# Blocks of routed rows filled across groups, and second-layer rows added to their tokens by scatter

## The chip, the cores and the metric

The kernel runs on 1 core of one Trainium2 chip. The metric is the device time of one launch in microseconds.

## What is computed

A graph attention layer over 6250 nodes and 100000 edges, then a mixture of experts on every node, each with a residual:

```
x = x + gnn(layernorm(x))      # attention over edges (4 heads of 64), layer norm, PReLU
z = layernorm(x)               # [6250, 256]
logits = z @ Wg + bg + bias    # 8 experts, the best two of each token
w = softmax(top2(logits))
h = relu(z @ W1[e] + b1[e])    # 256 -> 512, for each of the token's two experts
x = x + sum over the two of w * (h @ W2[e] + b2[e])    # 512 -> 256
```

Both expert layers are computed in float32 quality, each product from a high and a low part (three matmuls for one). Only the two chosen experts of a token are computed, so its row is sent to two places of a table sorted by expert.

## The kernel before

The nodes are 49 tiles of 128. A first part makes the tables of the attention, a second (the edge part, L558 to L886) walks 98 groups of 1024 edges: eight indirect gathers each on GpSimd (POOL, L648), weights on VectorE, sums per node by matmul. It ends at 1151 us of the span. The change touches the third part, the experts (L889 on), and a few loads of the second.

The third part works on 7 **groups** of 7 tiles (`TG`, `GRP`). For a group, VectorE and ScalarE scale the sums, add the bias, normalise, apply gain, bias and PReLU and add x (`scale_sums`, `add_bias`, `row_stats`, `row_root`, `affine`, `negative_part`, `positive_part`, `add_x`), normalise again (`second_norm`, into `xn2`), and find the two experts of every token (`columns` and `gate` on TensorE, `choose_first`, `choose_second`, `shares`), its rank among the rows of its expert (`ranks` on TensorE) and so its row in the sorted table (`places`). `store_x1` writes the tokens to memory. From group 2 on x is added by a DMA from POOL with an add into SBUF (`add_x` of POOL, L1115).

`scatter` (L1123, POOL) sends each tile by two indirect DMAs of 128 rows to `x_sorted`. Groups are joined to four **chunks** of 1, 2, 3 and 1 groups (`CHUNK_GROUPS`), each with its own table. The last group of a chunk makes the chunk's `block_table`: which expert each **block** of 128 rows belongs to, and its first row. A chunk has 2 * 7 * groups + 7 blocks, as each of the 8 experts can end in a part of a block, padded by `fill_pads`: 21 + 35 + 49 + 21 = 126 blocks.

A block is loaded by SP (`load_block`, two buffers), transposed (`x_columns`, L1608), split in high and low parts (`x_high` on ScalarE, `x_low` on VectorE, L1460), multiplied (`first_layer`, L1622 to L1624), transposed again (`hidden_columns`), split (`hidden_high`, `hidden_low`), multiplied again (`second_layer`, opened by the bias matmul of L1641), copied out of PSUM by ScalarE (`y_out_of_bank`, L1217) and stored by SP to `y_sorted` (`store_block`).

When a chunk's blocks are done, `gather` (L1141, POOL) fetches a tile's two rows per token from `y_sorted`, `load_x1` its tokens, `merge` (L1475, L1477, VectorE) adds them with the weights, `store_sum` writes the result. `rows_in_order` turns a token's row in `x_sorted` into its row in `y_sorted` first.

Every engine runs one list of **steps** (`for n in range(STEPS)`). Block b belongs to step 34 + b (`BLK0`); in it TensorE does the first layer of block b + 2, transposes block b + 3 and does the second layer of b. Group g starts its preparation at step `START[g]`, with fixed offsets for its stages; `MERGE_STEP` and `ORDER_STEP` place the merges. Steps have no barrier: engines wait on semaphores, in order of their lists.

Of the kernel before, what the change touches and what calls it, by code (L numbers as in the profile page):

```python
# [14 lines left out]
P = 128  # L15
# [28 lines left out]
CHUNK_GROUPS = (1, 2, 3, 1)  # L44
CHUNKS3 = len(CHUNK_GROUPS)
FIRST_GROUP = [sum(CHUNK_GROUPS[:k]) for k in range(CHUNKS3)]
LAST_GROUP = [f + n - 1 for f, n in zip(FIRST_GROUP, CHUNK_GROUPS)]
CHUNK_OF_GROUP = [k for k, n in enumerate(CHUNK_GROUPS) for _ in range(n)]
KBLK = [2 * TG * n + NX - 1 for n in CHUNK_GROUPS]
BASE = [sum(KBLK[:k]) for k in range(CHUNKS3)]  # L50
NBLK = sum(KBLK)
REGION = [(TG * n + 1) * P for n in CHUNK_GROUPS]
ROWS3 = [NX * r + NX * P for r in REGION]
XB = 2
START = [0, 18, 27, 36, 45, 54, 63]
BLK0 = START[0] + 34
MERGE_STEP = ([BLK0 + KBLK[0] + 3 + 3 * k for k in range(TG)] + [BLK0 + BASE[2] + 3 + 3 * k for k in range(2 * TG)]
              + [BLK0 + BASE[3] + 2 + 6 * k // 7 for k in range(3 * TG)] + [BLK0 + NBLK + 4 + k for k in range(TG)])
ORDER_STEP = [36, 60, 62, 88, 89, 90, 95]
STEPS = BLK0 + NBLK + TG + 8  # L60
assert not any(START[g] + 19 < n < START[g] + 24 for n in ORDER_STEP for g in range(GRP))
assert all(ORDER_STEP[g] > START[g] + 27 and ORDER_STEP[g] > START[LAST_GROUP[CHUNK_OF_GROUP[g]]] + 24 for g in range(GRP))

assert TILES % CH == 0 and NSUP % SLOTS == 2 and GRP * TG == TILES == TG * sum(CHUNK_GROUPS)
# [30 lines left out]
def build_program(nc, x, src_idx, dst_part, dst_row, W_src, W_dst, att_src, att_dst, bias, ln_gamma, ln_beta,  # L95
# [21 lines left out]
    x1_dram = nc.dram_tensor("x1_dram", [NP_, D], F32).ap()  # L117
    x1_tiles = x1_dram.rearrange("(t p) d -> p t d", p=P)
    x_sorted = [nc.dram_tensor(f"x_sorted{k}", [ROWS3[k], D], F32).ap() for k in range(CHUNKS3)]
    y_sorted = [nc.dram_tensor(f"y_sorted{k}", [KBLK[k] * P, D], F32).ap() for k in range(CHUNKS3)]  # L120
# [6 lines left out]
    with ExitStack() as whole:  # L127
# [34 lines left out]
        zero_out = sem("zero_out")  # L162

        with ExitStack() as edge_ctx:
# [41 lines left out]
            with ExitStack() as c:  # L206
                xs = nc.alloc_sbuf_tensor_at("xs", [P, TILES, D], F32, offset=region)
                hs = sb("hs", [P, 2 * CH, ROW], F32, c)
                a_tab = sb("a_tab", [P, TILES, 2 * HEADS], F32, c)
                xn = sb("xn", [P, CH, D], F32, c)  # L210
# [347 lines left out]
            with ExitStack() as c:  # L558
# [45 lines left out]
                def _(sp):  # L604
# [25 lines left out]
                    for s in range(NSUP - SLOTS - 2, NSUP - 2):  # L630
# [9 lines left out]
                    sp.wait_ge(w2_out, 32 * TURNS)  # L640

                @block.gpsimd
                def _(pool):
# [1075 lines left out]
```

## Time and profile before

| | |
|---|---|
| median of 3 runs | 1908.81 us (1907.15 to 1922.82) |
| the profiled execution | 1909.89 us, its span 1908.2 us |
| TensorE busy in the span | 1366.2 us (72%) |
| VectorE, ScalarE, POOL busy | 1142.6, 401.4, 984.1 us |
| third part | from 1151 us to the end |
| first and last second layer of a block | 1258.0 and 1875.4 us |

A row of the timeline gives start, duration, engine, line, operation and what it writes and reads, and in brackets the idle time of the engine before it with what ended it. Waits are summed by who waited for whom. The granted clock (PEclk) is the share of 2.4 GHz that TensorE was given. The landing time of a DMA runs from its issue.

### The profile page before, as it was taken

The page shows a single profiled execution, that of the slowest core. Times are in us where ns is not written, and L with a number is a line of the kernel's source. Part 1 is how long each engine was busy: PE and PEld are TensorE (multiplying, and loading weights), DVE is VectorE, ACT ScalarE, POOL GpSimd, SP SyncE. Part 2 cuts the span into 40 slices and gives each one's busy share as a digit, 9 for nine tenths or more (in the row PEclk, how much of TensorE's full clock was granted, in tenths as well). Part 3 has the DMA queues.
Part 4 walks back from the last instruction along what each step waited for, and adds up shares of the span by engine and source line. Part 5 has one row for each costly group of instructions (what it writes and reads, how often), then busy time and mean ns, then how long its engine had stood idle before and what let it go on. Part 6 is the DMA issues. An engine that isn't in the chain of part 4 may idle for free. (4 is left out here: it accounts for less than half of the span.)

```text
span 1908.2 us, 31591 instructions
## 1 busy us (share of the span) xinstructions
PE 1366.2 (72%) x7624; PEld 1093.2 (57%) x7625; DVE 1142.6 (60%) x2526; ACT 401.4 (21%) x1118; POOL 984.1 (52%) x1007
## 2 busy tenths in 40 slices
PE   0845567666677678788887881178688886999993
PEld 0733445455455556666666671167576775888872
DVE  7656545656566666666677675767478633433353
ACT  0730000000000000000000000245254433444441
POOL 0027777777777777777777740404215525110252
PEclk9976778778887878888998895589799988999996
DMA  6246555555555555555555538534345534432374
GB/s 197 78 156 196 149 145 161 159 149 138 155 161 154 145 150 162 161 151 140 157 162 154 135 103 294 169 78 137 119 125 149 154 111 134 124 107 92 117 214 137
DMA packets 182889, 280.22 MB, mean 147 GB/s; under 512 B 41008, under 2 KB 129329, under 8 KB 181832
## 3 DMA queue, kind: packets, MB, share of 16 engines
q0 software_dynamic: 51600, 134.71, 26.7%
q1 hardware_dynamic: 114642, 115.78, 19.2%
q10 hardware_dynamic: 16486, 28.08, 4.6%
q14 instruction: 120, 0.98, 0.2%
q8 instruction: 41, 0.67, 0.1%
HBM read 212.27 MB, written 70.48 MB: 148 GB/s over the span
## 5 line engine op out<-in xcount | busy, mean ns | idle before, releaser
L648 POOL DMA_INDIRECT msg<-h_src_table,idx x784 | 758.3, 967 | 247.3 <-issue 247.3
L868 PE MATMUL ps_agg<-msg,sel_e 128*128 128x260 f32 x2336 | 652.9, 445 | 70.1 <-DVE sel_e L766 70.1
L868 PEld LDWEIGHTS ps_agg<-msg,sel_e 128*128 128x128 f32 x2336 | 516.7, 225 | 185.2 <-DVE sel_e L766 88.6
L1123 POOL DMA_INDIRECT x_sorted<-xn,slot_i x98 | 112.8, 1151 | 228.2 <-DVE slot_i L1391 200.5
L742 DVE TENSOR_TENSOR msg<-msg,ps_w 128x2048 f32<-128x2048 f32 x98 | 223.4, 2280 | 0.3 <-ACT ps_w L658 0.3
L658 ACT ACTIVATE ps_w<-score 128x32 f32<-128x32 f32 x98 | 19.7, 201 | 903.2 <-DVE score L736 903.2
L766 DVE SCALAR_TENSOR_TENSOR sel_e<-ps_col,block_base,dst_f 128x1024 f32<-128x1024 f32 x146 | 187.2, 1282 | 35.9 <-issue 35.9
L1141 POOL DMA_INDIRECT S<-y_sorted,slot_i x84 | 80.0, 952 | 220.3 <-DMA y_sorted<-yb 132.5
L845 PE MATMUL ps_tab<-node_parts,sel_n 128*128 x1168 | 51.5, 177 | 193.2 <-DVE sel_n L709 185.4
L709 DVE TENSOR_SCALAR sel_n<-row_b,node_id 128x1024 bf16<-128x1024 int16 x146 | 70.0, 504 | 184.9 <-issue 179.1
L1460 DVE TENSOR_TENSOR xTl<-ps_x,xTh 128x256 fp32r<-128x256 f32 x126 | 53.2, 422 | 187.2 <-ACT xTh L1211 185.7
L845 PEld LDWEIGHTS ps_tab<-node_parts,sel_n 128*128 128x128 bf16 x1168 | 38.9, 98 | 210.4 <-issue 207.2
L1646 PE MATMUL ps_y<-w2h,hh 128*128 x504 | 158.5, 314 | 0.0
L1647 PE MATMUL ps_y<-w2l,hh 128*128 x504 | 144.1, 286 | 0.0
L1648 PE MATMUL ps_y<-w2h,hl 128*128 x504 | 143.9, 285 | 0.0
L1468 DVE TENSOR_TENSOR hl<-ps_t,hh 128x256 fp32r<-128x256 f32 x252 | 95.1, 419 | 69.6 <-ACT hh L1224 69.6
L1622 PE MATMUL ps_h<-w1h,xTh 128*128 x252 | 105.7, 419 | 15.9 <-DVE xTl L1460 14.7
L1646 PEld LDWEIGHTS ps_y<-w2h,hh 128*128 128x128 f32 x504 | 97.9, 194 | 16.0 <-issue 2.0
L1624 PE MATMUL ps_h<-w1h,xTl 128*128 x252 | 101.9, 404 | 0.0
L1623 PE MATMUL ps_h<-w1l,xTh 128*128 x252 | 101.5, 403 | 0.0
L1647 PEld LDWEIGHTS ps_y<-w2l,hh 128*128 128x128 f32 x504 | 98.5, 195 | 0.0
L1648 PEld LDWEIGHTS ps_y<-w2h,hl 128*128 128x128 f32 x504 | 98.4, 195 | 0.0
(200 smaller groups left out, 1789.8 us busy)
## 6 DMA issues: line engine op xcount, KB each, us to landing
row_b<-dst SPq DMA_DIRECT2D x98, 256.0 KB, 4.1
xb<-x_sorted SPq DMA_DIRECT2D x126, 128.0 KB, 2.2
y_sorted<-yb SPq DMA_DIRECT2D x126, 128.0 KB
msg<-h_src_table,idx POOLq DMA_INDIRECT x784
h<-in_W ACTq DMA_DIRECT2D x32, 256.0 KB, 3.4
w_dram<-w2s SPq DMA_DIRECT2D x32, 256.0 KB
h_src_table<-hs SPq DMA_DIRECT2D x7, 910.0 KB, 4.3
xs<-in_x SPq DMA_DIRECT2D x7, 896.0 KB, 5.7
```

Source lines behind the costliest of these rows:

```text
L648: nc.gpsimd.indirect_dma_start(out=msg[:, u, r, :], out_offset=None, in_=table, in_offset=bass.IndirectOffsetOnAxis(ap=idx[:, u, r:r + 1], ...
L742: nc.vector.tensor_tensor(h4, h4, ps_w[:, u % 2, 0:ET * HEADS].rearrange("p (r h) -> p r h", h=HEADS).unsqueeze(3) .to_broadcast([P, ET, H ...
L766: nc.vector.scalar_tensor_tensor(out=sel_e[:, slot, :, :], in0=ps_col[:, 0:P].unsqueeze(1).to_broadcast([P, ET, P]), scalar=block_base[:, ...
L868: m = nc.tensor.matmul(ps_agg[:, slot, 0:ROW], sel_e[:, slot, r, :], msg[:, u, r, :], start=r == 0, stop=r == ET - 1)
L1123: nc.gpsimd.indirect_dma_start(out=x_sorted[cc], out_offset=bass.IndirectOffsetOnAxis(ap=slot_i[:, q, t:t + 1], axis=0), in_=xn2[:, g % 2, ...
L1468: nc.vector.tensor_tensor(hl[:, b % 2, part], ps_t[:, v, 0:D], hh[:, b % 2, part].bitcast(F32), ALU.subtract).then_inc(hl_ready, 1)
L1622: nc.tensor.matmul(ps_h[:], high, w1h[:, e, k, :], start=k == 0, stop=False)
L1623: nc.tensor.matmul(ps_h[:], high, w1l[:, e, k, :], start=False, stop=False)
L1624: i = nc.tensor.matmul(ps_h[:], low, w1h[:, e, k, :], start=False, stop=k == KD - 1)
L1646: nc.tensor.matmul(ps_y[:, 0:D], high, w2h[:, e, m, :], start=False, stop=False)
L1647: nc.tensor.matmul(ps_y[:, 0:D], high, w2l[:, e, m, :], start=False, stop=False)
L1648: i = nc.tensor.matmul(ps_y[:, 0:D], low, w2h[:, e, m, :], start=False, stop=m == KH - 1)
```

## The change

1. There is one table `x_sorted` for all groups, and a block is computed in the stage of the group that fills it. Rows of an expert that don't fill a block stay for the next group's stage. `done` counts the blocks already taken, and only the last group pads. Stages have 7, then five times 14, then 28 blocks: 105.
2. A row is 258 wide: the token's 256 values, its weight (`shares` writes it) and its token number (`name_tokens`). `y_out_of_bank` multiplies by the weight. `add_block` (POOL) adds the block's 128 rows to the tokens in `acc_dram` by an indirect DMA with an add, and waits for the previous add to land first. `store_x1` has put x1 there. Pad rows name a row behind the tokens.
3. At the end `copy_out` copies `acc_dram` to the output, in 14 DMAs from SP and ScalarE's queue. `gather`, `merge`, `rows_in_order`, `y_sorted`, `store_block`, `load_x1` and `store_sum` are gone.
4. The block buffers are eight for two (`xb`) and four for two (`yb`). Blocks start at step 31. The stages of each group stand in a table `AT`; groups 3 to 6 are 14 steps apart.
5. `vec` and x of groups 0 and 1 lie where the last three gather buffers of the edge part were, and are loaded at its end. Some buffers share the place with others of earlier parts. The stores of the sums move from ScalarE's queue to SP's, and the four 1 MB fills of pad rows at the start of the edge part are gone.

The diff, cut to its core:

```diff
-KBLK = [2 * TG * n + NX - 1 for n in CHUNK_GROUPS]
+REGION = (TILES + 1) * P
+XW = D + 2
+KBLK = [2 * TG - NX + 1] + [2 * TG] * (GRP - 2) + [2 * TG + 2 * NX - 2]
-XB = 2
-START = [0, 18, 27, 36, 45, 54, 63]
-BLK0 = START[0] + 34
+XB, YB = 8, 4
+BLK0 = 31
+AT = [dict(scale=0, bias=1, stats=2, stats_b=3, root=4, norm=5, gamma=6, beta=7, neg=8, pos=9, add=10, columns=11,
+           again=12, again_b=13, root2=14, second=15, first_expert=16, second_expert=17, shares=18, places=19),
+      dict(scale=5, bias=5, stats=15, stats_b=15, root=20, norm=20, gamma=21, beta=22, neg=23, pos=24, add=25, columns=26,
+           again=26, again_b=27, root2=28, second=29, first_expert=31, second_expert=32, shares=33, places=34),
+      dict(scale=20, bias=20, stats=29, stats_b=30, root=33, norm=33, gamma=34, beta=34, neg=35, pos=35, add=35, columns=38,
+           again=38, again_b=39, root2=39, second=40, first_expert=42, second_expert=43, shares=44, places=45)]
+for begin in (36, 50, 64, 78):
+    AT.append(dict(scale=begin, bias=begin + 1, stats=begin + 2, stats_b=begin + 3, root=begin + 4, norm=begin + 5, gamma=begin + 7,
+                   beta=begin + 8, neg=begin + 9, pos=begin + 10, add=begin + 10, columns=begin + 13, again=begin + 13, again_b=begin + 14,
+                   root2=begin + 15, second=begin + 16, first_expert=begin + 18, second_expert=begin + 19, shares=begin + 20,
+                   places=begin + 21))
...
+                    sp.wait_ge(w2_out, 32 * TURNS)
+                    sp.wait_ge(msg_used, NSUP + 2)
+                    for k, v in enumerate((bias, ln_gamma, ln_beta, prelu_w)):
+                        sp.dma_start(vec[:, k, :], v.partition_broadcast(P)).then_inc(vec_in, 16)
+                    for g in range(DIRECT):
+                        sp.wait_ge(msg_used, NSUP + 3 + g)
+                        sp.dma_start(x_first[g][:], x_tiles[:, g * TG:(g + 1) * TG, :]).then_inc(x3_in[g], 16)
...
+            def copy_out(engine, half):
+
+                engine.wait_ge(added, 16 * NBLK)
+                for g in range(GRP):
+                    lo = g * TG * P + half * (TG * P // 2)
+                    rows = slice(lo, lo + TG * P // 2)
+                    engine.dma_start(out[rows, :].rearrange("(a b) d -> a (b d)", b=4), acc_dram[rows, :].rearrange("(a b) d -> a (b d)", b=4)).then_inc(copied, 16)
...
                 def load_block(b):
+                    g, k = stage_of(b)
+                    if b == 0:
+                        sp.wait_ge(pads_out, 32)
                     if k == 0:
+                        sp.wait_ge(scattered, 32 * TG * (g + 1))
+                        sp.wait_ge(table_ready, g + 1)
+                        if g == GRP - 1:
+                            sp.wait_ge(pads_out, 16 * (NX + 2))
                     if b >= XB:
-                        sp.wait_ge(xT_done, b - XB + 1)
+                        sp.wait_ge(added, 16 * (b - XB + 1))
...
+                    if b is not None and b + 5 < NBLK:
+                        load_block(b + 5)
+                copy_out(sp, 0)
...
+                def add_block(b):
+                    g, k = stage_of(b)
+                    pool.wait_ge(y_ready, b + 1)
+                    if k == 0:
+                        x1_stored(pool, g)
+                    if b:
+                        pool.wait_ge(added, 16 * b)
+                    nc.gpsimd.indirect_dma_start(
+                        out=acc_dram, out_offset=bass.IndirectOffsetOnAxis(ap=xb[:, b % XB, D + 1:XW].bitcast(I32), axis=0),
+                        in_=yb[:, b % YB, :], in_offset=None, compute_op=ALU.add).then_inc(added, 16)
 
                 for n in range(STEPS):
+                    b = block_of(n - 1)
+                    if b is not None:
+                        add_block(b)
+                    for g in groups_at(n, "shares"):
+                        name_tokens(g)
+                    for part in range(5):
+                        for g in groups_at(n - part, "places"):
+                            each = 3 if g >= DIRECT else TG
+                            for k in range(each * part, min(each * part + each, 2 * TG)):
+                                scatter(g, k)
+                    for g in groups_at(n, "add"):
+                        if g >= DIRECT:
+                            add_x(g)
...
-                    if b >= 2:
-                        act.wait_ge(y_out[b % 2], 16 * (b // 2))
-                    nc.scalar.copy(yb[:, b % 2, :], ps_y[:, 0:D]).then_inc(y_ready, 1)
+                    if b >= YB:
+                        act.wait_ge(added, 16 * (b - YB + 1))
+                    nc.scalar.activation(yb[:, b % YB, :], ps_y[:, 0:D], ACT.Identity, scale=xb[:, b % XB, D:D + 1]).then_inc(y_ready, 1)
```

## Rows read from the trace of the kernel before

**Rows 1.** The page, its first part: busy time, share, instructions of TensorE.
```profile
PE 1366.2 (72%) x7624; PEld 1093.2 (57%) x7625; DVE 1142.6 (60%) x2526; ACT 401.4 (21%) x1118; POOL 984.1 (52%) x1007
```

**Rows 2.** Windows: stretch, length; busy PE, PEld, DVE, ACT, POOL; PEclk, DMA share, GB/s.
```profile
1258.00:1565.00 307.00, 248.66 (x1544) 207.61 (x1543) 203.93 (x668) 137.15 (x365) 108.14 (x89) 0.90 0.46 131
1602.00:1803.00 201.00, 200.87 (x1301) 169.71 (x1300) 77.89 (x208) 97.70 (x261) 32.01 (x34) 1.00 0.36 108
```

**Rows 3.** The matmul that opens a second layer: timeline of two blocks; all 126.
```profile
1656.59 0.28 PE L1641 MATMUL ps_y<-bias_rows,ones 3*128 x1
1660.44 0.28 PE L1641 MATMUL ps_y<-bias_rows,ones 3*128 x1
...
L1641 PE MATMUL ps_y<-bias_rows,ones x126: 275/278/390, 1258.0 to 1875.4; 3*128 x126
```

**Rows 4.** Waits of TensorE from 1242 to 1880: total, times, longest us.
```profile
PE ps_x L1608 <- DMA xb<-x_sorted: 53.7, 14, 14.8
PE ps_h L1622 <- DVE xTl L1460: 14.7, 10, 2.5
```

**Rows 5.** Timeline: first and last of group 2's fourteen scatters; the transpose behind them.
```profile
1355.26 1.04 POOL L1123 DMA_INDIRECT x_sorted<-xn,slot_i  x1 [24.34 <-DVE slot_i L1391]
...
1371.76 0.96 POOL L1123 DMA_INDIRECT x_sorted<-xn,slot_i  x1 [0.30 <-issue]
...
1376.86 0.69 PE L1608 MATMUL ps_x<-ident,xb 128*128 128x128 f32 x2 [12.75 <-DMA xb<-x_sorted]
```

**Rows 6.** Timeline from the start of the third part to the first block.
```profile
1161.82 0.18 DVE L1282 TENSOR_SCALAR rden<-acc 128x28 f32<-128x28 f32 x1 [7.95 <-DMA vec<-in_prelu_w]
...
1199.66 0.22 DVE L1357 TENSOR_TENSOR logit<-ps_g,rstd 128x56 f32<-128x56 f32 x1 [1.83 <-PE ps_g L1586]
...
1211.73 0.17 DVE L1391 TENSOR_SCALAR slot_i<-slot_f 128x14 int32<-128x14 f32 x1
...
1212.20 1.02 POOL L1123 DMA_INDIRECT x_sorted<-xn,slot_i  x1 [60.91 <-DVE slot_i L1391]
...
1232.58 2.03 DVE L1341 TENSOR_TENSOR S<-S,X 128x1792 f32<-128x1792 f32 x1 [1.94 <-DMA X<-in_x]
1232.85 2.61 POOL L1123 DMA_INDIRECT x_sorted<-xn,slot_i  x1 [0.30 <-issue]
...
1235.76 0.97 POOL L1123 DMA_INDIRECT x_sorted<-xn,slot_i  x1 [0.30 <-issue]
...
1242.37 0.66 PE L1608 MATMUL ps_x<-ident,xb 128*128 128x128 f32 x2 [6.59 <-DMA xb<-x_sorted]
```

**Rows 7.** Groups of POOL's instructions in the third part: busy us, mean ns; idle before.
```profile
L1123 POOL DMA_INDIRECT x_sorted<-xn,slot_i x98 | 112.8, 1151 | 228.2 <-DVE slot_i L1391 200.5 <-issue 27.7
L1115 POOL DMA_DIRECT2D S<-in_x x5 | 8.9, 1779 | 72.6 <-DVE S L1335 72.6
```

**Rows 8.** DMA issues: count, KB each, median us to landing.
```profile
xb<-x_sorted SPq DMA_DIRECT2D x126, 128.0 KB, 2.2
x_dram<-S SPq DMA_DIRECT2D x7, 896.0 KB, 4.5
S<-in_x POOLq DMA_DIRECT2D x5, 896.0 KB, 9.1
x_sorted<-in_x SPq DMA_DIRECT2D x4, 1024.0 KB, 14.3
x_sorted<-xn,slot_i POOLq DMA_INDIRECT x98, 2.5
```

**Rows 9.** Windows (columns as in rows 2): a plain load; the DMA with an add.
```profile
1399.50:1401.50 2.00, 0.00 (x0) 0.00 (x0) 1.88 (x1) 0.00 (x0) 1.75 (x1) 0.98 1.08 377
1405.50:1407.50 2.00, 2.00 (x9) 1.90 (x9) 1.54 (x8) 0.37 (x1) 0.00 (x0) 0.50 1.24 200
```

**Rows 10.** Timeline of the end: the last group's first gather, the last merge.
```profile
1881.48 0.94 POOL L1141 DMA_INDIRECT S<-y_sorted,slot_i  x1 [21.71 <-DMA y_sorted<-yb]
...
1901.48 0.48 DVE L1477 SCALAR_TENSOR_TENSOR S<-S,wts 128x256 f32<-128x256 f32 x1
```

More of the change, by code:

```diff
@@ new lines @@
+for begin in (36, 50, 64, 78):
[3 more added lines that the diff above has]
+                   places=begin + 21))
+STEPS = BLK0 + NBLK + 2
+assert all(AT[g]["places"] <= BLK0 + BASE[g] - 4 for g in range(GRP))
@@ new lines, in load_block @@
+                    row = table_value(sp, row_reg, g, k, 1, NX * REGION + NX * P - P)
+                    sp.dma_start(xb[:, b % XB, :], x_sorted[bass.ds(row, P), :]).then_inc(xb_in[b % XB], 16)
+                for g in range(DIRECT, GRP):
+                    sp.dma_start(sums_tiles[:, g * TG:(g + 1) * TG, :], acc[:, g * TG:(g + 1) * TG, :]).then_inc(sums_out, 16)
+                load_sums(DIRECT)
+                for n in range(STEPS):
+                    for g in groups_at(n - 1, "add"):
+                        store_x1(g)
+                    for g in groups_at(n - 4, "second"):
+                        if g + 3 < GRP:
+                            load_sums(g + 3)
+                    for g in groups_at(n, "places"):
+                        if g == GRP - 1:
+                            fill_pads()
@@ L1390, in places, with block_table @@
                     dve.drain()
-                    nc.vector.tensor_scalar(slot_i[:, :, g * TG:(g + 1) * TG], slot_f[:], NX * region, None, ALU.add).then_inc(slot_ready, 1)
-                    if g in LAST_GROUP:
-                        nc.vector.memset(taken[:], 0.0)
+                    nc.vector.tensor_scalar(slot_i[:], slot_f[:], float(NX * REGION), None, ALU.add).then_inc(slot_ready, 1)
+                def block_table(g):
+                    last = g == GRP - 1
+                    count = ps_g[:, 128:128 + NX]
+                    full, free, ends, starts, work = (tab[:, k, :] for k in range(5))
+                    expert, step_k, row_k = (col[:, k:k + 1] for k in range(3))
+                    nc.vector.tensor_scalar(full_i[:], count, float(P - 1) if last else 0.0, None, ALU.add)
+                    if last:
+                        nc.vector.scalar_tensor_tensor(out=pads_f[:], in0=ramp[:], scalar=float(REGION), in1=count, op0=ALU.mult, op1=ALU.add)
@@ L1401, in block_table @@
                     dve.drain()
-                    count, blocks, ends, work8 = (cnt[:, k, :] for k in range(4))
-                    expert, begun, place_k, row_k = (col[:, k:k + 1] for k in range(4))
-                    nc.vector.tensor_copy(count, ps_g[:, 128:128 + NX])
-                    nc.vector.tensor_scalar(cnt_i[:], ps_g[:, 128:128 + NX], float(P - 1), None, ALU.add)
+                    nc.vector.tensor_copy(full, full_i[:])
                     dve.drain()
-                    nc.vector.tensor_scalar(cnt_i[:], cnt_i[:], 7, None, ALU.arith_shift_right)
@@ new lines, in block_table @@
+                    nc.vector.tensor_scalar(btab[:, g, 1:2], row_k, float(P), float(NX * REGION), ALU.mult, ALU.add).then_inc(table_ready, 1)
+                    if not last:
+                        nc.vector.tensor_scalar(starts, starts, -1.0, float(KBLK[g]), ALU.mult, ALU.add)
+                        dve.drain()
+                        nc.vector.scalar_tensor_tensor(out=starts, in0=starts, scalar=0.0, in1=free, op0=ALU.max, op1=ALU.min)
+                        dve.drain()
+                        nc.vector.tensor_tensor(done[:], done[:], starts, ALU.add)
@@ L1677, in _ @@
                         second_layer(b)
-                    for part in range(4):
-                        g = stage_group(n, 15 + part)
-                        if g is not None:
-                            gate(g, 2 * part, min(2 * part + 2, TG))
-                    g = stage_group(n, 23)
-                    if g is not None:
+                    for g, j in pairs_at(n, "columns"):
+                        gate(g, j)
+                    for g in groups_at(n + 1, "places"):
                         ranks(g)
```

571 lines of the change are left out of this document (202 added, 369 removed).

## The prediction, with its working

> **What bounds the kernel now.** Read the page first: TensorE is busy for 1366.2 us of 1908.2, 72% [rows 1]. That is an average over an edge part (to 1151 us), which the change leaves alone but for a few loads, and the expert part behind it, where all the change lies. So the second view is the windows of the expert part. From 1258 to 1565 us TensorE is busy 248.66 of 307 us at a granted clock of 0.90; from 1602 to 1803 it is busy 200.87 of 201 at 1.00 [rows 2]. The first stretch prepares groups beside the blocks, the second has blocks alone. The third view is the timeline at the matmul that opens a block's second layer: 3.85 us from one block to the next [rows 3] in the second stretch. I use 3.87 (52 blocks in the 201 us). The 126 of them run from 1258.0 to 1875.4 [rows 3], 617 us for 125 steps. At 3.87 they would take 484. The waits of TensorE name part of the other 133: 53.7 us for blocks to load, 14.7 for VectorE's low parts [rows 4]. The largest wait shows what kind it is: group 2's fourteen scatters go out one by one from 1355.26 to 1371.76, the first block behind them can be loaded only then, and TensorE stands for 12.75 us up to 1376.86 [rows 5]. So TensorE bounds the end, and in the first half scatters and preparation in front of it.
>
> **What goes.** Blocks are 7 + 5 x 14 + 28 = 105 for 126, since only the last group pads. 21 blocks at 3.87 are 81 us, on the path. The 98 gathers of results, the 49 loads of x1, the 98 passes of VectorE that merge and the 126 stores of y go too, nearly all beside other work. Only the last group's merge is on the path: from the last block (1875.4) to the last merge (1901.48 + 0.48) and its store [rows 3, 10].
>
> **The start.** The bias and gain vectors now arrive in the edge part, so VectorE's wait of 7.95 us for them goes [rows 6]. Group 0's gate values are there at 1199.66 but its slots only at 1211.73, because group 1's statistics and root are done between [rows 6]; now these come before or after, and I take 7 us off the 12. Slots at about 1196. The fourteen scatters took 1212.20 to 1236.7 [rows 6]; they take the same 25 us. But VectorE must still bring group 1 to its sum (five passes of 2.03 us [rows 6], a root, a scale), and TensorE transposes group 1 ahead of block 0. That puts the first block's transpose at 1230 for 1242.37 [rows 6]: 12 us gained.
>
> **Block 7.** Only 7 blocks come from group 0. Group 1's places are computed at step 34, the step after block 2's, and block 7 is transposed at step 35. Block 0's second layer opens at about 1243, step 34 at 1258. Fourteen scatters of group 1 at 1.26 us (an issue and its pause, [rows 5]) to 1.6 are 18 to 23 us, landing 2.5 and the block's load 2.2 more [rows 8]: step 35 begins at about 1285. So one stall of some 20 us stands here, like the one of [rows 5], which goes. From here 101 second layers remain (blocks 4 to 104): 68 with preparation (steps 35 to 102), 33 without.
>
> **The new chain.** Each block's 128 rows are now added to memory by one indirect DMA with an add, and POOL waits for the previous one to land before it issues the next. With a four deep yb, TensorE can lead by four blocks; so the cycle C of one add paces the blocks if C is over 3.87 us. No row shows such a DMA. Bounds: plain scatters of the same 128 KB land 2.5 us after issue [rows 8]; POOL starts 0.3 us after its releaser where a slot was awaited, 0.7 where a landing was [rows 6, 10]. That gives C = 2.8 to 3.2 with a free add. The nearest row that adds is S<-in_x, 896 KB into SBUF: 9.1 us to landing, where the plain move of the same size takes 4.5 [rows 8]. If all 4.6 us were fixed, C = 2.5 + 4.6 + 0.7 = 7.8. The windows part the two: while an add ran, the DMA engines were full at 200 GB/s, while a plain transfer moved 377 [rows 9]. 917 kB at 200 are 4.6 us of the 9.1, so 4.5 are fixed, of which 0.8 is the longer issue of seven times the rows (1.779 us of POOL for 0.96 [rows 7]): 3.7. A plain one has 2.1 fixed (2.5 less 0.35 for 131 kB at 377). So an add of a block lands in 2.1 + 0.65 = 2.8 us if only its bytes cost more, in 3.7 + 0.65 = 4.4 if the whole difference comes with each DMA, and C is 3.5 to 5.1. I take 4.4, a little over the middle, as the destination is memory here and must be read ahead of the write.
> The fit in the Trainium skill (DMA: Bandwidth & Descriptors, section Anatomy of one DMA) gives a DMA from POOL a fixed 2.0 us and its bytes at 436 GB/s. By it an add of a block would land in 2.3 us, C would be 3.0 and TensorE would set the pace; for the 896 KB add it gives 4.1 us, and the trace has 9.1, so here it does not hold for adds.
>
> **A prepared step.** Of 307 us for 50 blocks [rows 2], 193 are bare blocks; some 35 are two long gaps at the first block of a chunk, one of them that of [rows 5]; the other 79 over some 5.7 groups are 14 us a group. A group now has 14 steps for 9: 54 + 14 = 68 us if TensorE and VectorE pace it. On POOL the same 14 steps hold nine adds alone and five with three scatters behind the add: 1.26 + 3 x 1.26 = 5.0 us, plus what VectorE's large passes cost. POOL's issue takes 0.96 us, but 2.61 when it begins beside a VectorE pass over two SBUF tiles [rows 6], and the scatters' mean is 1.151 us [rows 7]. With 0.35 us for an add and 0.5 for a scatter step, 9 x 4.75 + 5 x 5.5 = 70 us. Both engines wait for one another now and then: 70, so 5.0 a step, 68 x 5.0 = 340. Without the slower issues it would be 66 and the sum 20 us less.
> The Trainium skill (SBUF — State Buffer, section SBUF: two separate sides) says that a VectorE op with two SBUF inputs and a GpSimd op that reads SBUF exclude one another for a whole instruction. The trace agrees, with 2.61 for 0.96 us.
>
> **Other edits.** yb is now an activation with a scale and no longer a copy; ScalarE is idle for half of each step [rows 2], so a few tenths are hidden. Writing both copies of xn2 costs ScalarE some 0.25 us a tile, hidden. Loads eight buffers deep take SP's waits for sums and x1 off the blocks (part of the 53.7 of [rows 4]); I count that inside the stalls that go. Rows of 1032 bytes for 1024 change nothing: 0. block_table now runs for each group, about 4 us of small VectorE ops for three more groups, in steps with slack. A group's last scatters are issued two steps before its first block is transposed, group 2's in the same step; with POOL behind by a step they come late: 10 us in all (0 to 30).
>
> **The end.** After the last add lands (4 us) 14 DMAs copy 6.42 MB from memory to memory. At 377 GB/s [rows 9] that is 17 us; at the pace of x_sorted<-in_x, four of 1 MB in some 20 us or 205 GB/s (median landing 14.3, [rows 8]), 31. I take 25 and 3 to start and land: 32 with the add, where the end now takes 32.8 from the opening of the last second layer.
>
> **Sum.** 1285 + 340 + 10 + 33 x 4.4 (145) + 32 = 1812 us of span, against 1908.2. The profiled execution took 1909.89, 1.7 more, and the median of the runs is 1908.81: so 1814.
>
> **Rivals.**
> *TensorE paces* (C under 3.9, small DMAs being mostly latency): 1285 + 331 + 5 + 128 + 4 + 20 = 1773, and 1755 if group 1's scatters go out without VectorE beside them. Chance 0.17.
> *The add is dear*: the chain of adds alone ends at 1285 + 101 C + 42, which is 1908 at C = 5.75. At 6.5 it is 1984. For it: 4.6 us more for the add of [rows 8], in a place that is waited for 101 times; against it: half of that is bandwidth [rows 9]. From 5.75 on the change is slower; chance 0.13. Between 4.9 and 5.75 it is faster by less, about 1862: 0.11.
> *Each group starves*: POOL, kept late by adds, delays the scatters, and each of five groups costs the 12.75 us of [rows 5] and its slow clock, some 16: 1812 + 80 = 1892. For it: scatters now stand behind adds on one in-order engine; against it: yb and xb buffers let POOL catch up meanwhile. Chance 0.06.
> *As forecast* (C 3.9 to 4.9), 1770 to 1850: 0.53.
>
> **Chances and range.** Within 1% of 1909 is about what can't be told from no change. Faster by over 1% are the forecast, TensorE paces and most of the middle: 0.80. Slower: the dear add, 0.14. Same: 0.06. The range 1755 to 1885 holds the first, the forecast and the middle, some 8 in 10.
>
> **What would show it.** Right: adds at 105 starts, each about 4.4 us behind the one before in the last 33 blocks, POOL's wait put down to the add's landing; 5.0 us a block before that; one TensorE wait of about 20 us near 1265; a copy of some 28 us at the end. Wrong: blocks 3.87 apart at the end (the add is hidden); adds over 5.75 apart; a start of blocks later than 1240; a copy over 40 us.

## The result, and the profile after

The changed kernel takes 1906.74 us (median of 20 runs, 1900.64 to 1913.35) where the kernel before took 1913.13 beside it: ratio 0.9968, 95% interval 0.9953 to 0.9982. That is 6 us less, where 95 were forecast. The profiled execution's span is 1903.7 us, the forecast's 1812.

The page of the changed kernel: its first part, and the lines of POOL's adds and of its scatters.

```profile
PE 1299.7 (68%) x7123; PEld 1035.9 (54%) x7124; DVE 1078.3 (57%) x2381; ACT 383.2 (20%) x1013; POOL 1064.4 (56%) x1024
...
L1100 POOL DMA_INDIRECT acc_dram<-yb,xb x105 | 167.9, 1599 | 336.0 <-ACT yb L1180 174.8
...
L1089 POOL DMA_INDIRECT x_sorted<-xn,slot_i x98 | 120.2, 1226 | 71.8 <-DVE slot_i L1349 43.4
```

TensorE is busy for 66.5 us less than in [rows 1]: the work did go. Yet the matmuls that open second layers run from 1242.5 to 1858.6 us, 616.1 us for 105 blocks, where [rows 3] has 617.4 for 126. Their line in the changed kernel:

```profile
L1548 PE MATMUL ps_y<-bias_rows,ones x105: 275/278/391, 1242.5 to 1858.6; 3*128 x105
```

Now the windows that answer to [rows 2]: the blocks 4 to 72, prepared for groups 2 to 6 (68 steps), and blocks alone. Same columns.

```profile
1289.70:1726.30 436.60, 330.40 (x1992) 276.08 (x1991) 220.49 (x727) 180.48 (x443) 201.07 (x145) 0.85 0.43 90
...
1739.00:1797.00 58.00, 58.00 (x375) 48.97 (x374) 17.72 (x45) 29.76 (x75) 20.15 (x13) 1.00 0.36 59
```

And TensorE's waits in the first of them (total, times, longest):

```profile
PE ps_q L1486 <- DMA S<-in_x: 37.2, 5, 9.8
PE ps_h L1529 <- DVE xTl L1404: 34.1, 12, 5.0
PE ps_x L1515 <- DMA xb<-x_sorted: 30.3, 6, 11.6
PE ps_y L1548 <- ACT yb L1180: 2.8, 5, 0.7
PE ps_g L1495 <- ACT xTg L1158: 1.7, 1, 1.7
```

These five are 106.1 us, and with 330.4 busy they make the whole stretch. Three sizeable waits stand here, not one: for x of the group being prepared, for VectorE's low parts, and for rows of blocks. I call them the x wait, the low-part wait and the row wait. The granted clock is 0.85 over the stretch, and 1.00 where TensorE never waits.

The timeline around one group, the one whose places are ready at 1525, and the x of the group behind it (POOL, then VectorE, then TensorE and SP's queue):

```profile
1525.08 0.99 POOL L1089 DMA_INDIRECT x_sorted<-xn,slot_i  x1 [2.58 <-DVE slot_i L1349]
...
1530.86 1.37 POOL L1089 DMA_INDIRECT x_sorted<-xn,slot_i  x1 [0.30 <-issue]
1532.54 2.80 POOL L1089 DMA_INDIRECT x_sorted<-xn,slot_i  x1 [0.30 <-issue]
1535.64 0.97 POOL L1089 DMA_INDIRECT x_sorted<-xn,slot_i  x1 [0.30 <-issue]
1536.92 1.61 POOL L1100 DMA_INDIRECT acc_dram<-yb,xb  x1 [0.30 <-issue]
...
1550.75 1.79 POOL L1081 DMA_DIRECT2D S<-in_x  x1
...
1556.11 0.98 POOL L1089 DMA_INDIRECT x_sorted<-xn,slot_i  x1 [0.30 <-issue]
...
1532.47 2.03 DVE L1279 TENSOR_TENSOR S<-S,vec 128x1792 f32<-128x1792 f32 x1
...
1542.17 2.02 DVE L1288 SCALAR_TENSOR_TENSOR S<-S,X 128x1792 f32<-128x1792 f32 x1
...
1559.49 0.38 SPq L1019 DMA_DIRECT2D acc_dram<-S  x1
1559.52 1.11 PE L1486 MATMUL ps_q<-ident,S 128*128 128x128 f32 x4 [9.65 <-DMA S<-in_x]
...
1562.16 4.16 SPq L1040 DMA_DIRECT2D xb<-x_sorted  x4
...
1564.73 0.69 PE L1515 MATMUL ps_x<-ident,xb 128*128 128x128 f32 x2 [1.54 <-DMA xb<-x_sorted]
```

POOL has work without a pause from 1525.1 to 1557.1, 32 us: fourteen scatters, four adds of results, and the addition of x to the next group's tokens. VectorE has finished those tokens at 1544.2, but in POOL's list the addition of x comes behind that step's scatters and goes out at 1550.75. TensorE transposes them at 1559.52, after a wait of 9.65 us. The token store of SP (L1019) waits for the same data, and the loads of the next blocks (L1040) stand behind it: TensorE stops a second time, for 1.54 us up to 1564.73. From one block to the next this takes 18.2 us.

Of the row wait only 7.6 us are such short stops. The other two stand elsewhere: 11.57 us at the first block of group 2, whose scatters end late like those of [rows 5], and 11.08 us up to 1715.09. That one is SP's own. In the step in which the last group's places are known, SP's list has the eight fills of pad rows (L1026) ahead of the load of block 73:

```profile
1702.30 8.28 SPq L1026 DMA_DIRECT2D x_sorted<-x_sorted  x8
1711.06 3.06 SPq L1040 DMA_DIRECT2D xb<-x_sorted  x4
...
1715.09 0.69 PE L1515 MATMUL ps_x<-ident,xb 128*128 128x128 f32 x2 [11.08 <-DMA xb<-x_sorted]
```

Block 73 belongs to the group before, and its rows had long been there. POOL has no part in this stop.

### The profile page after: what moved, and what is told of

It reads as the page before. It is cut to its first block and busy times, and to the rows that moved or that the text cites. A ratio compares the mean times of both kernels' runs of the same rounds, so it can differ in the third digit from the quotient of the medians.

```text
span 1903.7 us, 29401 instructions
## 1 busy us (share of the span) xinstructions
PE 1299.7 (68%) x7123; PEld 1035.9 (54%) x7124; DVE 1078.3 (57%) x2381; ACT 383.2 (20%) x1013; POOL 1064.4 (56%) x1024
## 5 line engine op out<-in xcount | busy, mean ns | idle before, releaser
L1100 POOL DMA_INDIRECT acc_dram<-yb,xb x105 | 167.9, 1599 | 336.0 <-ACT yb L1180 174.8
L1404 DVE TENSOR_TENSOR xTl<-ps_x,xTh 128x256 fp32r<-128x256 f32 x105 | 44.4, 423 | 254.2 <-ACT xTh L1174 254.0
L1553 PE MATMUL ps_y<-w2h,hh 128*128 x420 | 132.7, 316 | 0.0
L1555 PE MATMUL ps_y<-w2h,hl 128*128 x420 | 121.6, 290 | 0.0
L1554 PE MATMUL ps_y<-w2l,hh 128*128 x420 | 121.4, 289 | 0.0
L1529 PE MATMUL ps_h<-w1h,xTh 128*128 x210 | 95.0, 453 | 36.8 <-DVE xTl L1404 36.5
L1412 DVE TENSOR_TENSOR hl<-ps_t,hh 128x256 fp32r<-128x256 f32 x210 | 79.2, 419 | 58.7 <-ACT hh L1187 58.7
L1174 ACT CAST xTh<-ps_x 128x256 fp32r<-128x256 f32 x105 | 39.0, 371 | 274.8 <-PE ps_x L1515 274.8
L1530 PE MATMUL ps_h<-w1l,xTh 128*128 x210 | 90.1, 429 | 0.0
L1531 PE MATMUL ps_h<-w1h,xTl 128*128 x210 | 89.9, 428 | 0.0
L1553 PEld LDWEIGHTS ps_y<-w2h,hh 128*128 128x128 f32 x420 | 82.5, 197 | 13.3 <-issue 1.6
L1515 PE MATMUL ps_x<-ident,xb 128*128 128x128 f32 x210 | 44.4, 296 | 60.8 <-DMA xb<-x_sorted 60.6
```

Source lines behind the costliest of these rows:

```text
L1100: nc.gpsimd.indirect_dma_start(out=acc_dram, out_offset=bass.IndirectOffsetOnAxis(ap=xb[:, b % XB, D + 1:XW].bitcast(I32), axis=0), in_=yb ...
L1529: nc.tensor.matmul(ps_h[:], high, w1h[:, e, k, :], start=k == 0, stop=False)
L1530: nc.tensor.matmul(ps_h[:], high, w1l[:, e, k, :], start=False, stop=False)
L1531: i = nc.tensor.matmul(ps_h[:], low, w1h[:, e, k, :], start=False, stop=k == KD - 1)
L1553: nc.tensor.matmul(ps_y[:, 0:D], high, w2h[:, e, m, :], start=False, stop=False)
L1554: nc.tensor.matmul(ps_y[:, 0:D], high, w2l[:, e, m, :], start=False, stop=False)
```

## Experiments

"Stretch" is the time from the second layer of block 4 to that of block 72, in the one profiled execution of each kernel; changed kernel 436.6 us. Every ratio is to the kernel before as it was measured beside that run; its medians were 1912.59, 1910.43, 1913.99, 1916.72 and 1919.57.

**Are 21 blocks worth their time?** 21 blocks of pad rows at the end:

```diff
-KBLK = [2 * TG - NX + 1] + [2 * TG] * (GRP - 2) + [2 * TG + 2 * NX - 2]
+KBLK = [2 * TG - NX + 1] + [2 * TG] * (GRP - 2) + [2 * TG + 2 * NX - 2 + 21]
```

> The changed kernel with 21 blocks of pad rows more behind the last group, so that it has as many blocks as the kernel before. It prices the 21 blocks that the change takes away. If they were on the path at the pace of the chain of adds, 21 x 4.45 = 93 us more, 2000. If only TensorE's pace counts, 81 us more, 1988. If the last stage has slack that hides them, under 40 us.

2007.39 us, 1.048 (1.0448 to 1.0512): 100 us more than the changed kernel. In the profiled executions 97 of them come behind block 72, 4.6 a block. So a block at the end, where nothing is prepared, costs its full pace. What a block costs in the stages from which the change took blocks this run doesn't show.

Up to block 72 this kernel does the same work as the changed one, and its stretch took 443.0 us for 436.6, with an x wait of 35.2 and a row wait of 31.4. Differences of 6 us in a stretch, or of 2 us in a wait, say nothing.

**The add itself.** A plain write of the same rows; every wait stays, only the adding is left out:

```diff
-                        in_=yb[:, b % YB, :], in_offset=None, compute_op=ALU.add).then_inc(added, 16)
+                        in_=yb[:, b % YB, :], in_offset=None).then_inc(added, 16)
```

> The indirect DMA of each block writes its rows instead of adding them (the add is left out, so the tokens' sums are not made); all waits and all bytes sent stay. It prices the add by itself. In the last 33 blocks the cycle falls from 4.45 us to 3.0 to 3.5, so TensorE paces them at 3.87: 19 us less there. POOL's issue falls from 1.56 us to about 0.96. Theory A: five adds with each group's scatters are 3 us shorter, so some 15 us more are gained over five groups: 1865 to 1875. Theory B: every block is up to 0.6 us shorter at least and the gaps shrink with the chain, 1800 to 1845. Theory C: only the 19 us, 1885.

1879.75 us, 0.983 (0.9813 to 0.9847). Its windows for the stretch (431.7 us), and its largest wait there:

```profile
1289.00:1720.70 431.70, 331.39 (x1991) 275.94 (x1990) 219.15 (x727) 180.20 (x443) 166.07 (x146) 0.85 0.32 91
...
PE ps_q L1486 <- DMA S<-in_x: 34.7, 5, 9.0
```

The stretch is 5 us shorter, which can't be told from none. 26 us come from block 72 to the end (151.0 for 177.4 us), where TensorE now paces the blocks at 3.9. So the add's price sets the end, not the stretch. The median issue on POOL falls from 1.556 to 0.958 us.

**When the groups begin, and how thick the scatters lie.** Three steps earlier for groups 3 to 6, then two scatters a step for three, alone and together:

```diff
-for begin in (36, 50, 64, 78):
+for begin in (33, 47, 61, 75):
...
-                    for part in range(5):
+                    for part in range(7):
-                            each = 3 if g >= DIRECT else TG
+                            each = 2 if g > DIRECT else 3 if g == DIRECT else TG
```

> Groups 3 to 6 are prepared three steps earlier, so each one's scatters start three steps earlier against its first block; no work is added or removed. Theory A (the scatters of a group, fourteen of them with five adds between, hold POOL for some 40 us and so end late): the four gaps of 18 to 19 us that the changed kernel has at blocks 31, 45, 59 and 69 shrink by 10 to 15 us each, and the time falls by 20 to 55 us to 1850 to 1885; what then binds is POOL's own 84 us a group. Theory B (the chain of adds, 4.45 us a block, paces all of it): no change, 1900 to 1910. Theory C (VectorE's preparation is what is late): TensorE waits for low parts instead, within 10 us of the changed kernel.

> Groups 3 to 6 of the changed kernel with two scatters behind each add in seven steps instead of three in five, at their old steps. The last scatter now stands in the very step that transposes the group's first block. If the place of the last scatter in POOL's list sets the gap, the gaps of 18 us grow by up to 10: 1915 to 1935. If x's DMA, which stands behind fewer scatters, sets it, the time falls to 1885 to 1900.

> Three steps earlier as in the first run, and two scatters behind each add in seven steps instead of three in five. Theory A: a step on POOL with two scatters takes about 6.5 us for 8.0, nearer to the add's own 4.45, and TensorE is held back less in the steps between; 10 to 30 us less than the first run, 1835 to 1860. Theory B: no change, 1900 to 1910. Theory C: as the first run.

Earlier groups alone: 1898.68 us, 0.9924 (0.9906 to 0.9942), stretch 428.2; the gaps come three blocks earlier and stay 17 us, the x wait is 36.3. Two a step alone: 1932.74, 1.0103 (1.0064 to 1.0142); the x wait falls to 22.7, but the last scatters come too late for the group's first block and the row wait is 56.1 for 30.3. Both: 1884.65, 0.9861 (0.9836 to 0.9886), x wait 21.9, row wait 30.9. With fewer scatters ahead of it, x comes earlier; the room must be there at the other end.

**The order of POOL's and SP's lists.** The addition of x ahead of a step's scatters; with the two edits above, the token store three steps later on SP; and all of it together:

```diff
+                    for g in groups_at(n, "add"):
+                        if g > DIRECT:
+                            add_x(g)
                     for part in range(5):
...
-                        store_x1(g)
...
+                    for g in groups_at(n - 1 - 3, "add"):
+                        if g > DIRECT:
+                            store_x1(g)
```

> In the changed kernel, POOL issues the DMA that adds x to groups 3 to 6 ahead of that step's scatters and not behind them; nothing else moves. TensorE's waits for it (37.2 us in five, up to 9.8) should shrink by some 4 to 6 us each in four groups. Theory A1 (the late scatters of the group alone set the gap): the wait moves from the transposes of the tokens to the load of the next block, the time stays within 5 us of 1906. Theory A2 (the late x holds TensorE, and with it SP's store of the tokens and the block loads behind it): 15 to 25 us less, 1882 to 1892.

> The second run's kernel (1885 us) with SP's store of the tokens three steps later alone; x's DMA stays behind the scatters. If SP's blocked list is the main part of the gap, most of the gain of the run before stands here: 1860 to 1870. If the wait of TensorE itself for x is, nothing: 1880 to 1887.

> The second run's kernel (three steps earlier, two scatters a step; 1885 us) with x's DMA ahead of the scatters and SP's store of the tokens three steps later, so that no load of a block stands behind the wait for x. Theory A2 (everything that waits on POOL's in-order list, one tie behind the other): the gaps of 11.7 to 17 us at blocks 28, 42, 56 and 66 fall to under 8, 20 to 35 us less, 1850 to 1865. Theory A1: the gap is still the scatters', under 8 us less, 1877 to 1885. Theory B (the chain of adds): 14 blocks take 62 us at least and the stretch has 80, so it allows either.

x first, alone: 1901.61 us, 0.9951 (0.9928 to 0.9975). The x wait falls from 37.2 to 21.8, and the row wait rises from 30.3 to 38.9: half moves on, and the time is not clearly apart from the changed kernel's 0.9968. The late store with the two edits: 1880.83, 0.983 (0.9805 to 0.9856), not clearly apart from those two alone; the short stops of 1.2 to 1.3 us behind the x wait are gone, 3.7 us in three groups. All of it: 1873.79 us, 0.9793 (0.9768 to 0.9818), stretch 400.8, the fastest that computes everything; it beats both kernels.

**Scatters beside VectorE's passes.** The scatter at 1532.54 above takes 2.80 us beside the pass at 1532.47. First, groups three steps earlier with their scatters three steps behind the places; then the large gain, bias and PReLU passes of groups 3 to 6 on one tile of seven, the rest left out (the two PReLU passes are cut in the same way):

```diff
-                    for part in range(5):
-                        for g in groups_at(n - part, "places"):
+                    for late in range(5 + 3):
+                        for g in groups_at(n - late, "places"):
+                            part = late
...
+                            part -= 3 if g > DIRECT else 0
...
-                    nc.vector.tensor_tensor(S[:, g % 3, :, 0:D], S[:, g % 3, :, 0:D], row(k, TG), (ALU.mult, ALU.add)[k - 1])
+                    n = 1 if g > DIRECT else TG
+                    nc.vector.tensor_tensor(S[:, g % 3, 0:n, 0:D], S[:, g % 3, 0:n, 0:D], row(k, n), (ALU.mult, ALU.add)[k - 1])
```

> Groups 3 to 6 three steps earlier, but their scatters start three steps after their places, so against the blocks the scatters stand where the changed kernel has them; what differs is which VectorE passes they fall beside (the last steps of the gain, bias and PReLU passes of the next group are over by then). Theory A with the shared port as a main part: a step with three scatters takes 6 to 6.5 us for 8.0, gaps shrink by 5 to 8 us each, 1870 to 1885. If POOL's own issues make up the 8.0 us, no change: 1895 to 1910. Theory B and C: no change.

> The changed kernel with VectorE's gain, bias and PReLU passes of groups 3 to 6 done on one tile of seven (the rest is left out), so that four passes of 2.03 us beside the scatters become about 0.4. It prices what these passes cost POOL's issues. If the shared port lengthens them, the scatters' mean in this stretch falls from 1.21 to near 1.0 us, a step with three scatters from 7.65 to 6.3 us or less, and the time by 25 to 40 us, 1865 to 1880. If POOL's issues are long by themselves, the step stays over 7.2 us and only TensorE's waits for low parts go, under 15 us.

The first gave 1891.29 us, 0.9885 (0.9867 to 0.9903), a little below the 0.9924 of earlier groups alone, and the scatters' mean in the stretch is 1059 ns for 1212. But this edit does a second thing: in POOL's list the addition of x now stands behind three scatters and not behind twelve, and the x wait is 23.7 us, against 36.3 with earlier groups alone. So it doesn't say which of the two gave the time.

The second leaves POOL's list as it is: 1893.12 us, 0.9905 (0.9872 to 0.9937). POOL's scatters in the stretch, first of the changed kernel, then of the one with small passes (count, busy us, mean ns, idle before):

```profile
L1089 POOL DMA_INDIRECT x_sorted<-xn,slot_i x68 | 82.4, 1212 | 24.9 <-issue 19.8 <-DVE slot_i L1349 5.1
```

```profile
L1089 POOL DMA_INDIRECT x_sorted<-xn,slot_i x68 | 66.3, 975 | 24.8 <-issue 18.9 <-DVE slot_i L1352 5.3 <-DMA acc_dram<-yb,xb 0.6
```

Without large passes the mean is 975 ns, close to the 956 of a scatter undisturbed: 16 us of POOL in the stretch come from VectorE. The time falls by 12 us or so, part of which is VectorE's own relief (the low-part wait is 27.3 for 34.1). A later try, the fastest version's edits with groups 13 steps apart and three scatters a step, three steps late, lost instead:

> All parts kept: the fastest version's edits with groups 13 steps apart, and each group's scatters three to a step, three steps after the places are known, so that they fall behind VectorE's passes and not beside them. If scatters lengthened by VectorE's passes carry weight in what is left, 1855 to 1868 us; if the count of POOL's work in a step carries it, three scatters a step delay the adds as before and the time is 1873 to 1890 us.

1896.96 us, 0.989 (0.9857 to 0.9923). TensorE's wait for ScalarE's yb, which waits for adds, is 18.1 us in the stretch for 0.9 in the fastest version. Thicker and later scatters were tried together here, so the loss is of the two. Groups 13 steps apart with two scatters a step gave 1875.07 us, 0.9788 (0.9759 to 0.9818), no different from 14:

> The run of 1874 us (three steps earlier, two scatters, x's DMA first, store late) with the groups' preparation 13 steps apart for 14, so that groups 4, 5, 6 are 1, 2, 3 steps earlier still. If lateness of the scatters is what is left, some 2 to 4 us for each group, 1855 to 1870. If what is left is VectorE's and POOL's work itself in the stretch, it moves to another step: 1870 to 1880.

**Depth of yb.** Two buffers for four:

> The changed kernel with two buffers for results instead of four, so TensorE can lead POOL's chain of adds by two blocks less. If the lead carries TensorE over POOL's scatter steps, each of these 25 steps holds it back earlier but the gap behind them shrinks by as much, since POOL is behind either way: within 10 us of 1906. If the lead is worth its whole length, 2 x 4.45 us a group, 30 to 50 us more. The last 33 blocks are paced by the chain with two as with four.

1912.34 us, 0.9987 (0.9967 to 1.0007): no loss that can be told. TensorE's wait for yb rises from 10.0 to 31.2 us between 1230 and 1880, its x wait falls from 37.2 to 28.6. Waits change names; the sum hardly moves.

**Adds off POOL.** Each block's result is stored by ScalarE's queue to memory of its own, one after the other. The adding is left out:

```diff
-                    b = block_of(n - 1)
-                    if b is not None:
-                        add_block(b)
...
+                    act.wait_ge(y_ready, b + 1)
+                    if b:
+                        act.wait_ge(added, 16 * b)
+                    act.dma_start(y_flat[b * P:(b + 1) * P, :], yb[:, b % YB, :]).then_inc(added, 16)
```

> The changed kernel with the adds taken off POOL: each block's result is stored plainly to memory of its own by ScalarE's queue, each store still waiting for the one before; that the results are added to the tokens is left out. POOL keeps the scatters and the additions of x. Theory A (POOL's in-order list, adds and scatters together, sets the gap of about 18 us at each group's begin): without adds POOL has 14 x 1.2 us of scatters and one x addition a group, the group's preparation ends early, the gaps go, the 68 prepared blocks take about 5.0 us each instead of 6.4, and the time is about 1800 to 1840 us. Rival, A2/C (the gaps come from the transfers and VectorE's passes of the preparation, whatever POOL does): the gaps stay at 15 to 20 us, and only the last stretch gains as in the kernel with plain writes on POOL, 1875 to 1885 us.

> The same, adds taken off POOL (and the adding left out), on the fastest version so far (groups begun earlier, two scatters a step, x's addition ahead of the scatters, the token store later on SP). Theory A: POOL's list was what was left there too, so 1785 to 1820 us, with TensorE busy or waiting for a transfer of a block's rows only. Rival: what is left there (1873 us) is VectorE's and TensorE's own work at a low granted clock, so 1855 us or more.

1853.02 us, 0.9665 (0.9636 to 0.9694), and on the fastest version 1828.7, 0.9541 (0.9512 to 0.9569). Of the first, windows and waits of the stretch:

```profile
1292.30:1702.20 409.90, 323.29 (x1992) 269.71 (x1991) 219.41 (x727) 180.60 (x443) 99.97 (x80) 0.89 0.36 97
...
PE ps_h L1531 <- DVE xTl L1406: 34.0, 12, 5.3
PE ps_x L1517 <- DMA xb<-x_sorted: 24.2, 6, 11.2
PE ps_q L1488 <- DMA S<-in_x: 22.8, 5, 7.5
```

Both theories missed, in either run: the stretch loses 27 us of its excess, not all and not none, and the times lie between their ranges. The low-part wait is what it was. The x wait keeps 22.8 us: the DMA that adds x takes 8.6 us from issue to landing in the changed kernel and 8.8 here (medians of five), so the transfer itself is no faster, and TensorE comes for the tokens before it has landed.

**The low-part wait.** The timeline of the changed kernel shows its 5 us: the last of 20-odd small operations of the block table (L1400), a gain pass, and only then the low part (L1404) for which TensorE waits. VectorE, then TensorE:

```profile
1614.05 0.17 DVE L1362 TENSOR_SCALAR full_i<-full_i 128x8 int32<-128x8 int32 x1
...
1618.41 0.17 DVE L1400 TENSOR_TENSOR done<-done,tab 128x8 f32<-128x8 f32 x1
1618.65 2.03 DVE L1279 TENSOR_TENSOR S<-S,vec 128x1792 f32<-128x1792 f32 x1
1620.60 0.42 DVE L1404 TENSOR_TENSOR xTl<-ps_x,xTh 128x256 fp32r<-128x256 f32 x1
...
1621.26 0.79 PE L1529 MATMUL ps_h<-w1h,xTh 128*128 x1 [5.03 <-DVE xTl L1404]
```

So the tables of groups 3 to 5 were made four steps later, on the changed kernel, on the fastest version, and on that one with the adds off POOL (the adding left out):

```diff
+TABLE_LATE = [0, 0, 0, 4, 4, 4, 0]
...
                     if at["places"] == n:
                         places(g)
+                    if at["places"] + TABLE_LATE[g] == n:
                         block_table(g)
```

> The changed kernel with the block tables of groups 3 to 5 made four steps after their places, not in the same step. Theory C (the 10.9 us steps at blocks 27, 41 and 55, where TensorE waits 5.0 us for the low parts, come from some 4 us of small table operations and a 2.03 us pass ahead of them in VectorE's list): these three steps fall to 6 to 8 us, TensorE's waits for low parts from 36.5 to about 25 us, and the time is 8 to 14 us less than the changed kernel's, 1893 to 1899 us. Rival: VectorE's work is the same in sum and x's transfer or the block loads are late anyway, so the wait only moves: within 3 us of 1907.

> The same edit on the fastest version that keeps all parts (1874 us). Theory C: 1862 to 1868 us. Rival, that the wait only moves: 1871 to 1877 us.

> The same edit on that version with the adds taken off POOL and the adding left out (1829 us). With POOL free of adds nothing there delays x or the scatters. Theory C: the low parts' 29 us of waits fall by 8 to 12 us and the time to 1817 to 1822 us. Rival: 1827 to 1831 us.

1913.7 us, 0.9972 (0.9951 to 0.9992); 1875.33, 0.9777 (0.9748 to 0.9806); 1811.11, 0.9432 (0.9401 to 0.9464). The first two have gained nothing that can be told. The waits of the stretch say why. The changed kernel with late tables:

```profile
PE ps_q L1488 <- DMA S<-in_x: 59.7, 5, 16.9
PE ps_x L1517 <- DMA xb<-x_sorted: 30.6, 6, 11.7
PE ps_h L1531 <- DVE xTl L1405: 19.8, 12, 4.6
```

The low-part wait fell by 14.3 us, as theory C had it, and the x wait rose by 22.5. Now windows and waits of the fastest version with adds off POOL and late tables:

```profile
1297.30:1665.20 367.90, 315.19 (x1992) 264.32 (x1991) 214.33 (x723) 180.91 (x443) 93.36 (x80) 0.92 0.40 108
...
PE ps_q L1497 <- DMA S<-in_x: 20.8, 5, 4.8
PE ps_h L1540 <- DVE xTl L1414: 15.3, 12, 2.3
```

With POOL free of adds the same edit shortens the stretch from 387.4 to 367.9 us, where the low-part wait falls from 29.3 to 15.3, and the x wait stays at 20.8 (21.2 without it). With adds on POOL the same version's x wait rises from 17.8 to 36.5 and its stretch stays (400.8 and 401.5). So with adds on POOL its list is what ends last, and what another engine gives back is waited for at x. The two answers together settle it.

## Why the prediction was wrong

The terms of the sum, with what each measured in the profiled execution:

| term | forecast | measured |
|---|---|---|
| up to block 4's second layer | 1285 | 1289.7 |
| 68 prepared steps and the boundary waits | 340 + 10 | 436.6 |
| last 33 blocks, to the start of the last add | 145 | 150.2 (1726.3 to 1876.5) |
| the end | 32 | 27.2 (1876.5 to 1903.7) |
| span | 1812 | 1903.7 |

**Start: right.** Block 0 is transposed at 1230.8 for 1230, and its second layer opens at 1242.5 for 1243. The stall named in front of block 4 is there, a wait of 24.0 us for some 20; 5 us late.

**The new chain: right.** The last adds:

```profile
1867.53 1.57 POOL L1100 DMA_INDIRECT acc_dram<-yb,xb  x1 [2.86 <-DMA acc_dram<-yb,xb]
1871.98 1.56 POOL L1100 DMA_INDIRECT acc_dram<-yb,xb  x1 [2.89 <-DMA acc_dram<-yb,xb]
1876.48 1.55 POOL L1100 DMA_INDIRECT acc_dram<-yb,xb  x1 [2.94 <-DMA acc_dram<-yb,xb]
...
DMA to landing us min/median/max: 3.5/3.8/7.5
```

The last line is the landing of all 105 in the view of that line. C is 4.45 to 4.5 us for 4.4, made of 3.7 us of landing and 0.7 to the next start. The rows gave 3.5 to 5.1, and the choice inside was an argument, so that it hit so closely is partly luck. From block 74 to 90 TensorE runs ahead of it at 3.87 us a block (the window from 1739 to 1797), behind that at the pace of the adds. The dear add did not come.

**The end: right**, with 24 us of copying for 28.

**A prepared step: wrong, and all of the miss is here.** 87 us of the 92. "54 + 14 = 68 us if TensorE and VectorE pace it" comes to 68 / 14 x 68 = 330 us, and TensorE was busy for 330.4. That they agree is luck. The 14 us were taken from a total in which TensorE also waits: it is busy for 248.66 of the 307 us in [rows 2], which leaves some 10 us of own work a group beside the blocks, not 14. The changed kernel has 13.4 at a granted clock of 0.85, the version that waits least 10.4 at 0.92. On top of this, "both engines wait for one another now and then" was priced at 2 us a group and the boundaries at 10 us in all, 20 us together, and the waits were 106. Five parts of the working failed in it:

1. *POOL's cost.* "1.26 + 3 x 1.26 = 5.0", with 0.5 more for VectorE, took the add's issue as that of a plain one. It is 1.56 us, and a scatter beside a pass up to 2.80. Five scatter steps were to take 27.5 us, with no term for the addition of x that stands among them. With it, and without the first step's add, they hold POOL for 32 us (1525.1 to 1557.1).
2. *What stands behind POOL.* The working named the group's first block as the one that scatters make late. The next group's x stands in the same list: it went out 6.6 us after VectorE was done. With the adds off POOL the x wait falls from 37.2 to 22.8 and the stretch by 27 us. The other 22.8 had no term either: the DMA needs 8.6 us to land, and the tokens are wanted three steps behind its own.
3. *"block_table now runs for each group, in steps with slack": cost 0.* It shares its step with the next group's gain pass, and both stand ahead of a block's low part: 5.0 us a time. With the tables four steps later and the adds off POOL, the stretch is 19.5 us shorter. With the adds on POOL that gain is waited for at x.
4. *The pad fills.* No term stands for them. SP makes the eight in 8.3 us ahead of a load, and TensorE waits 11.1 us. The stop stays when POOL is freed (11.2 us) and in the last version (10.6 us). This is read from the traces; no run moved the fills.
5. *The token store.* It waits for x and holds the block loads behind it, a small part of the row wait: with the store later, 3.7 us of short stops are gone.

The rival *each group starves* named the right queue and nearly the right size (1892, against a span of 1903.7), if not x as the one that waits behind it. The size is luck: it put 80 us down to POOL kept late by adds, and taking the adds off POOL gave 27 in the stretch. It got a chance of 0.06, because "yb and xb buffers let POOL catch up meanwhile". They do, between groups: POOL itself waits for results for 121 us of the stretch. But a preparation runs beside blocks in every step, and what is waited for is not only a block: x and low parts have no such buffers.

Left open: the rest. With adds off POOL and tables late the stretch is 367.9 us, with 315.2 busy, 20.8 of x wait, 15.3 of low-part wait and 13.0 of row wait, still above 350. Its x wait is no longer a queue's. VectorE has finished one group's tokens at 1499.02, POOL issues the DMA at 1499.32, and TensorE still waits, up to 1509.24. Its largest gap, 18.0 us from one block to the next, is that of the pad fills:

```profile
1629.91 8.79 SPq L1028 DMA_DIRECT2D x_sorted<-x_sorted  x8
...
1642.61 0.69 PE L1526 MATMUL ps_x<-ident,xb 128*128 128x128 f32 x2 [10.64 <-DMA xb<-x_sorted]
```

Nothing was tried against either.

The low clock is part of it too: the granted clock was 0.85 in the stretch, 0.89 with adds off POOL and 0.92 in the last version, each with less waiting, and TensorE's busy time went from 330.4 to 323.3 and 315.2 us. From 1559.5 to 1564.0, right behind the 9.65 us wait, the granted clock was 0.50, the lower of its two levels, and first-layer matmuls took 0.63 us there for 0.40 at a granted 1.00. A wait thus costs more than its length.

## What to carry to other kernels

When work is moved onto an engine with an in-order list, price its issue there by a run of its own kind, and then list everything that already stands in that list and who waits for each; the first customer is not the only one. The same holds for the queue that loads: one burst of small DMAs in it can stop everything behind. Removing blocks from the bounding engine is sure to pay only in stretches where it is busy all the time: this kernel gave 21 blocks back in waits of the preparation, one behind another. And take a cost a group from busy time and waits apart, not from the length of an old window, which has its waits in it. An edit that frees an engine which doesn't end last shows nothing; try it with the suspected bound taken away, and the two answers together name the bound.

## What the hardware showed unexpectedly

An indirect DMA with an add holds POOL for 1.556 us at each issue, a plain write of the same rows for 0.958. It lands in 3.8 us (median), where plain scatters took 2.5 [rows 8].

A scatter's issue takes up to 2.80 us beside a pass of VectorE that reads two tiles in SBUF, and an add's up to 3.05 (one at 1357.12, beside a pass at 1356.65). Cutting the passes took the mean from 1212 to 975 ns. The Trainium skill (SBUF — State Buffer, section SBUF: two separate sides) has such operations of the two engines exclude one another for a whole instruction. This trace agrees: the longest scatter is 1.84 us over the undisturbed 0.96, within the pass's 2.03 us.

The closing copy from memory to memory moved 6.42 MB in some 24 us, 268 GB/s, faster than the 205 of the nearest row before.
